# GpSimd's mask conversion moves from the head of its loop body to behind the normalised x

## The chip, the cores and the metric

The program runs on all eight cores of one Trainium2 chip. Each core computes the whole attention for the keys, values and queries of its copy of the batch (rotated, so that its own batches come first) and the second half, a product-key expert layer, for its own sixteen batches (8 of the 64 token tiles) alone. The cores exchange nothing. The metric is the device time of one execution in microseconds, that of the slowest core.

## The reference, cut to what matters

The input x has 128 batches of 64 tokens with 128 channels. The reference normalises x, attends with 16 heads of width 8 to a context of the same shape, adds the gated result to x, normalises again (z) and adds a gated expert layer.

```python
...
Q = (query @ W_q.T).reshape(b, q_len, NUM_HEADS, HEAD_DIM).transpose(0, 2, 1, 3)
K = (keys @ W_k.T).reshape(b, k_len, NUM_HEADS, HEAD_DIM).transpose(0, 2, 1, 3)
V = (values @ W_v.T).reshape(b, k_len, NUM_HEADS, HEAD_DIM).transpose(0, 2, 1, 3)
scores = jnp.einsum('bhqd,bhkd->bhqk', Q, K) * scale
...
scores = scores + bias
scores = jnp.where(mask[:, None, :, :] == 0, -jnp.inf, scores)
m = jnp.max(scores, axis=-1, keepdims=True)
e = jnp.exp(scores - m)
attn = e / (1.0 + jnp.sum(e, axis=-1, keepdims=True))
out = jnp.einsum('bhqk,bhkd->bhqd', attn, V)
...
x = x + jnp.tanh(g_xattn[0]) * _L0_xattn_ref(_layernorm(x, axis=-1), ctx_1024, ctx_1024, L0_xattn_W_q, L0_xattn_W_k, L0_xattn_W_v, L0_xattn_W_o, itok_BxS_8_8191, itok_BxS2_1_8191, mask_BxSxS2_if1)
x = x + jnp.tanh(g_ffn[0]) * _L0_ffn_ref(_layernorm(x, axis=-1), L0_ffn_gamma, L0_ffn_beta, L0_ffn_w_q, L0_ffn_keys, L0_ffn_key_in, L0_ffn_key_out)
```

The mask of 64 x 64 integers per batch is the input that the change is about: wherever it is 0, a large negative number is added to the score.

## The kernel before, in words

The tokens lie in 64 tiles of 128 (two batches of 64 tokens each), and four tiles form a group, so there are 16 groups. The attention is a software pipeline over 64 steps, one tile in each; every engine has its own list of instructions in program order, and waits on semaphores. Which engine does what for a group:

- SyncE issues all transfers. For each group it loads the context (line 370), writes q and k as pairs of 16-bit high and low parts to a buffer in DRAM (lines 375 and 380) and reads them back in another layout as the operands of the scores, in fourteen transfers of 64 to 128 KB (k at lines 390 and 395, q at line 404). Its list is strictly in order: in the loop body for index g stand the context of group g+3, the operands of group g+1, the write of q and k of group g+2, and, for even g, a load of mask and of x for two groups each (lines 366 and 361).
- TensorE transposes the normalised x (885), projects q (890), k (898) and v (907), and makes the scores: first the mask term (932), which multiplies the converted mask by a large negative diagonal, then the heads (938). It transposes the probabilities (948), multiplies them by v (963) and transposes z (918).
- VectorE takes the maxima of the scores (1310), subtracts them (1281), adds the attention to x, and makes the statistics for the two normalisations (1164).
- ScalarE evacuates, exponentiates and makes the high 16-bit parts of the context (700, 701), q (705) and k.
- GpSimd makes the roots of the variances from VectorE's statistics, the normalised x and z, the low 16-bit parts (what the high part leaves over) of context, q and k, and it converts the mask from 32-bit integers to 0 or 1 in 16 bits.

The change is in GpSimd's loop. One turn of it is called a pass here, counted by its loop index g from 0. A pass of index g does, in this order: the mask of group g+1 (`mask_term`, line 553); mean and variance from the statistics (`ln_variance`, 498 and 500); the root (`ln_root`, 509 to 518); the normalised x of group g+3 (`normalise_x`, line 526); the low part of the context of group g+3 (`c_low`, 547), that of q of group g+2 (`q_low`, 539); the normalised z of group g-2 (also line 526); and the low part of k of group g+2 (`k_low`, 543).

The waits around it: `mask_term(g + 1)` waits for the scores of group g-1 and the load of the mask, since it overwrites one of two buffers; `ln_variance(g + 1)` waits for VectorE's statistics, the last of which come in the first step of group g, after that step's scores; `c_low` waits for ScalarE's high part of the context. SyncE's write of q waits for `q_low`, its write of k for `k_low`, and all that stands behind these writes in its list waits with them. TensorE's scores of a group wait for the operands and for the mask of that group.

Of the kernel before, what the change touches and what calls it, by code (L numbers as in the profile page):

```python
# [31 lines left out]
NG = T // G4  # L32
# [42 lines left out]
def wait(eng, sem, value):  # L75

    if value > 0:
        eng.wait_ge(sem, value)
# [33 lines left out]
def gated_block(nc, x, ctx_T, kpos, mask_T, g_x, g_f, wq_T, wk_T, wv_T, wo_T, gamma, beta, w_ffn, keys_T,  # L112
# [10 lines left out]
    with es:  # L123
# [202 lines left out]
        def x_stats_at(g):  # L326

            return (g // 2, G4 * (g % 2)) if g < 4 else (g - 2, 0)
# [147 lines left out]
        def _(pool):  # L476
# [15 lines left out]
            def ln_variance(n):  # L492

                nonlocal ln_count
                par, sl = n % 2, ln_slots(n)
                wait(pool, stat1_ok, x_stats_by(n))
                wait(pool, stat2_ok, G4 * (n - 2))
                pool.tensor_scalar(ln_var[:, par, sl], ln_in[:, par, sl, 2], 4.0 / D, 4.0 * EPS, ALU.mult,  # L498
                                   ALU.add).then_inc(var_ok, 1)
                pool.tensor_scalar(ln_mean[:, par, sl], ln_in[:, par, sl, 1], -1.0, None, ALU.mult).then_inc(ln_step, 1)  # L500
                ln_count += 1

            def ln_root(n):

                nonlocal ln_count
                par, sl = n % 2, ln_slots(n)
                var, y, a = ln_var[:, par, sl], ln_pow[:, par, sl], ln_a[:, sl]
                pool.wait_ge(var_ok, n + 1)
                pool.tensor_tensor(y, var, minus_half.broadcast_to(list(var.shape)), ALU.pow).then_inc(ln_step, 1)  # L509
                pool.wait_ge(ln_step, ln_count + 1)  # L510
                ln_count += 1
                pool.tensor_tensor(a, y, y, ALU.mult).then_inc(ln_step, 1)
                pool.wait_ge(ln_step, ln_count + 1)
                pool.tensor_tensor(a, a, var, ALU.mult).then_inc(ln_step, 1)
                pool.wait_ge(ln_step, ln_count + 2)
                pool.tensor_scalar(a, a, -1.0, 3.0, ALU.mult, ALU.add).then_inc(ln_step, 1)
                pool.wait_ge(ln_step, ln_count + 3)
                pool.tensor_tensor(ln_rstd[:, par, sl], a, y, ALU.mult).then_inc(ln_step, 1)
                pool.wait_ge(ln_step, ln_count + 4)
                ln_count += 4  # L520

            def normalise(dst, g, at, some, done):
                n, slot = at
                for t in some:
                    i = slot + t
                    pool.tensor_scalar(dst[:, t, :], X[:, G4 * g + t, :], ln_mean[:, n % 2, i:i + 1],  # L526
                                       ln_rstd[:, n % 2, i:i + 1], ALU.add, ALU.mult).then_inc(done, 1)

            def normalise_x(g, some):
                wait(pool, x_T, g - 1)  # L530
                normalise(xnb[g % 2], g, x_stats_at(g), some, xn_ok)

            def normalise_z(g):
                wait(pool, z_T, g - 1)
                normalise(znb[g % 2], g, z_stats_at(g), range(G4), zn_ok)

            def q_low(g):
                pool.wait_ge(q_hi, g + 1)
                pool.tensor_tensor(QHL[:, 1], qF, QHL[:, 0], ALU.subtract).then_inc(q_sb, 1)

            def k_low(g):
                pool.wait_ge(k_hi, g + 1)
                pool.tensor_tensor(KHL[:, 1], kF, KHL[:, 0], ALU.subtract).then_inc(k_sb, 1)

            def c_low(g):
                pool.wait_ge(c_hi, g + 1)
                pool.tensor_tensor(cP[g % 2][:, 1], cT[g % 2], cP[g % 2][:, 0], ALU.subtract).then_inc(c_sb, 1)  # L547

            def mask_term(g):
                wait(pool, in_m[G4 * g // XPIECE], 16)  # L550
                wait(pool, scores_ok, G4 * (g - 1))
                n, at = divmod(G4 * g, XPIECE)
                pool.tensor_scalar(mb[g % 2], maskI[:, n % MASK_SLOTS, at:at + G4], 0.0, None, ALU.is_equal).then_inc(mask_ok, 1)
# [15 lines left out]
            def number_table(g):  # L569

                if 2 <= g < 2 + TABLE_PIECES:
                    v = slice((g - 2) * HI // TABLE_PIECES, (g - 1) * HI // TABLE_PIECES)
                    pool.iota(iota[:, v], pattern=[[1, HI // TABLE_PIECES], [0, PACK]], base=v.start, channel_multiplier=0,
                              allow_small_or_imprecise_dtypes=True).then_inc(iota_ok, 1)
                if g in (3 + TABLE_PIECES, 4 + TABLE_PIECES):
                    c = slice(0, NC // 2) if g == 3 + TABLE_PIECES else slice(NC // 2, NC)
                    pool.memset(planes[:, c], 0.0).then_inc(iota_ok, 1)

            for g in range(NG + 1):
                if g + 1 < NG:  # L580
                    mask_term(g + 1)
                if g >= 1:
                    if g <= 2:
                        pool.wait_ge(xn_first, 4 * (g + 1))
                    ln_variance(g + 1)
                    ln_root(g + 1)
                if g + 3 < NG:
                    normalise_x(g + 3, range(G4))
                    c_low(g + 3)
                if g + 2 < NG:  # L590
                    q_low(g + 2)
                if g >= 2:
                    normalise_z(g - 2)
                if g + 2 < NG:
                    k_low(g + 2)
                number_table(g)
# [973 lines left out]
```

## Time and profile before

| | us |
|---|---|
| median of three runs | 434.42 |
| lowest and highest of the runs | 431.12, 437.81 |
| the profiled execution | 432.67 |
| its span, first to last instruction of the slowest core | 430.8 |
| TensorE busy | 344.7 (80%) |
| VectorE busy | 363.7 (84%) |
| ScalarE busy | 258.8 (60%) |
| GpSimd busy | 211.0 (49%) |
| GpSimd, mask conversion (16) | 24.3 |

The span holds a start of about 44 us, the attention loop to about 285 us and the expert layer behind it. In the page's 40 slices TensorE is busy for nine tenths or more in nearly every slice of the attention loop, and GpSimd for four to eight tenths. A busy share alone says nothing of waits; for these the chain of waits and the waits themselves are read below. In these views PE is TensorE, PEld its weight load, DVE VectorE, ACT ScalarE, POOL GpSimd, SP SyncE, and SPq the queue on which SyncE issues transfers. AR and A are two large areas of SBUF in which most tiles lie, PS is PSUM.

### The profile page before, as it was taken

To read this page: it belongs to the slowest core of one execution; us is meant where nothing else is said; L and a number is where in the kernel's file an instruction comes from. 1 tells how busy PE (TensorE), PEld (TensorE's weight loads), DVE (VectorE), ACT (ScalarE), POOL (GpSimd) and SP (SyncE) were. 2 spreads that over 40 slices of the span, in tenths; PEclk is the share of its full clock that TensorE was granted. 3 is DMA by queue.
4 is the path that set the end of the run, shared out by engine and by line. 5 is a ranking of instruction groups with operands and counts; after the bars stand their busy time and mean duration, and the time that the engine had idled before them with its cause. 6 is when DMAs were issued, how large, how long until landed. Compare 5 with 4: busy or idle time off the path is not lost.

```text
span 430.8 us, 14740 instructions; the slowest of 8 cores (420.9 to 430.8 us)
## 1 busy us (share of the span) xinstructions
PE 344.7 (80%) x5782; PEld 282.2 (65%) x5782; DVE 363.7 (84%) x1131; ACT 258.8 (60%) x533; POOL 211.0 (49%) x394
## 2 busy tenths in 40 slices
PE   0455999989989999999999999989975032659985
PEld 0222787877877787887888878778652032538885
DVE  6543789888988999989999899966799999999962
ACT  2333988979968988978988886653644101312110
POOL 6750644866968866775796663322114644100000
PEclk9755999999999999999999999996998565657669
DMA  6547664574374373583544343700000000000000
GB/s 173 135 103 190 179 142 139 118 164 135 107 188 131 108 202 111 140 192 97 172 101 120 93 120 83 228 2 2 0 1 2 0 2 2 2 3 3 15 14 26
DMA packets 54485, 40.32 MB, mean 94 GB/s; under 512 B 7440, under 2 KB 46352, under 8 KB 54416
## 3 DMA queue, kind: packets, MB, share of 16 engines
q1 hardware_dynamic: 54416, 39.38, 35.1%
q8 instruction: 46, 0.75, 0.8%
q14 instruction: 23, 0.19, 0.2%
HBM read 29.92 MB, written 9.18 MB: 91 GB/s over the span
## 4 chain that ended last, share of the span: by engine, by line
DVE 27%; PE 18%; DMA 16%; POOL 12%; SPq 12%; issue 8%; ACT 5%; DVEq 0%; POOLq 0%; ACTq 0%
DMA AR<-in_ctx_T 7%; SPq L390 5%; DVE A L1379 5%; DVE AR L1454 5%; DMA AR<-q_d 4%; SPq L404 4%; POOL AR L526 4%; DMA k_d<-AR 3%; DVE AR L1441 3%; PE PS L948 2%; PE PS L963 2%; PE PS L1132 2%; DVE AR L1310 2%; POOL ln_pow L509 2%; DVE AR L1405 2%
## 5 line engine op out<-in xcount | busy, mean ns | idle before, releaser
L1310 DVE TENSOR_REDUCE AR<-PS 128x16 f32<-128x1024 f32 x64 | 78.0, 1219 | 26.9 <-PE PS L938 26.9
L778 ACT ACTIVATE AR<-PS 128x512 f32<-128x512 f32 x128 | 69.8, 600 | 29.6 <-PE PS L948 29.0
L1281 DVE TENSOR_TENSOR AR<-PS,AR 128x512 f32<-128x512 f32 x128 | 82.2, 684 | 1.2
L783 ACT ACTIVATE AR<-AR 128x512 f32<-128x512 f32 x128 | 74.2, 639 | 0.0
L963 PE MATMUL PS<-AR 128*64 128x18 f32 x2048 | 71.5, 213 | 0.6 <-issue 0.6
L948 PE MATMUL PS<-idf,AR 128*128 128x128 f32 x512 | 69.8, 280 | 0.0
L963 PEld LDWEIGHTS PS<-AR 128*64 128x64 f32 x2048 | 65.0, 138 | 4.7 <-issue 0.7
L948 PEld LDWEIGHTS PS<-idf,AR 128*128 128x128 f32 x512 | 56.3, 142 | 1.5
L526 POOL TENSOR_SCALAR AR<-X,ln_mean,ln_rstd 128x128 f32<-128x128 f32 x112 | 48.6, 449 | 1.6
L498 POOL TENSOR_SCALAR ln_var<-ln_in 128x8 f32<-128x8 f32 (+1 forms) x18 | 3.7, 207 | 70.7 <-DVE ln_in L1164 70.6
L932 PE MATMUL PS<-masked,AR 64*128 64x512 bf16 x128 | 28.1, 394 | 11.5 <-DMA AR<-q_d 10.7
L1379 DVE TENSOR_TENSOR A<-AR,iota 128x4096 f16<-128x4096 f16 x16 | 36.9, 2310 | 0.0
L867 ACT ACTIVATE AR<-PS 128x512 f16<-128x512 f32 x16 | 9.4, 594 | 41.2 <-PE PS L1113 41.2
L938 PEld LDWEIGHTS PS<-AR 64*128 64x128 f16 x1024 | 28.2, 113 | 6.4 <-issue 0.5
L1081 PE MATMUL PS<-idh,planes 128*128 128x128 f16 x80 | 8.4, 300 | 28.4 <-POOL planes L654 17.5
L932 PEld LDWEIGHTS PS<-masked,AR 64*128 64x128 bf16 x128 | 6.8, 93 | 36.2 <-issue 19.7
L938 PE MATMUL PS<-AR 64*128 64x64 f16 x1024 | 29.2, 196 | 0.0
L547 POOL TENSOR_TENSOR A<-AR,A 128x512 f16<-128x512 f32 x13 | 15.2, 1169 | 27.3 <-ACT AR L701 27.3
L1113 PEld LDWEIGHTS PS<-AR,A 64*128 64x128 f16 x1024 | 18.6, 114 | 14.4 <-DVE A L1379 12.4
L1113 PE MATMUL PS<-AR,A 64*128 64x16 f16 x1024 | 19.7, 176 | 9.8 <-DVE AR L1493 8.6
L1081 PEld LDWEIGHTS PS<-idh,planes 128*128 128x128 f16 x80 | 7.9, 141 | 29.4 <-POOL planes L654 18.3
L509 POOL TENSOR_TENSOR ln_pow<-ln_var,minus_half 128x8 f32<-128x8 f32 (+1 forms) x18 | 26.9, 1492 | 0.0
(143 smaller groups left out, 739.2 us busy)
## 6 DMA issues: line engine op xcount, KB each, us to landing
AR<-k_d SPq DMA_DIRECT2D x96, 64.0 KB, 3.1
AR<-q_d SPq DMA_DIRECT2D x96, 64.0 KB, 3.9
X<-in_x SPq DMA_DIRECT2D x8, 512.0 KB, 8.0
AR<-in_ctx_T SPq DMA_DIRECT2D x16, 256.0 KB, 6.0
AR<-in_mask_T SPq DMA_DIRECT2D x8, 512.0 KB, 6.3
k_d<-AR SPq DMA_DIRECT2D x16, 256.0 KB, 2.3
q_d<-AR SPq DMA_DIRECT2D x16, 256.0 KB, 2.8
AR<-kpos_d SPq DMA_DIRECT2D x16, 128.0 KB, 4.5
```

Source lines behind the costliest of these rows:

```text
L509: pool.tensor_tensor(y, var, minus_half.broadcast_to(list(var.shape)), ALU.pow).then_inc(ln_step, 1)
L526: pool.tensor_scalar(dst[:, t, :], X[:, G4 * g + t, :], ln_mean[:, n % 2, i:i + 1], ln_rstd[:, n % 2, i:i + 1], ALU.add, ALU.mult).then_in ...
L778: act.activation(e_sb[:, 512 * n:512 * n + 512], PS[:, 5 + n, :], ACT.Copy).then_inc(e_T_sb, 1)
L783: act.activation(e[:, 512 * n:512 * n + 512], e[:, 512 * n:512 * n + 512], ACT.Exp, scale=1.0 / SCORE).then_inc(probs, 1)
L932: pe.matmul(PS[:, 3 + n, :].rearrange("p (h k) -> p h k", k=S), mb[par][r, t], masked[r, r].unsqueeze(1).broadcast_to([64, HG, S]), start= ...
L938: last = pe.matmul(PS[:, 3 + n, S * h:S * h + S], Qp[par][r, h].rearrange("p c s t -> p (c s) t")[:, :, t], Kp[par][r, h, t], start=False, ...
L948: last = pe.transpose(PS[:, 5 + n, c * P:c * P + P], E[i % 2][:, 2 * p:2 * p + 2, :].rearrange("p h k -> p (h k)"), idf)
L963: last = pe.matmul(PS[64 * c:64 * c + 64, tail_bank(i // 2), at + 18 * p:at + 18 * p + 18], ET[i % 2][:, p, 64 * c:64 * c + 64], Vt[g % VB ...
L1113: last = pe.matmul(PS[:, 2 * (n % RING) + a, 2 * LO * t:2 * LO * t + 2 * LO], A[r, n % A_SLOTS, u, :, k], Bm[p % 2].rearrange("p u c l k - ...
L1281: dve.tensor_tensor(E[i % 2][:, hs, :], PS[:, 3 + n, :].rearrange("p (h k) -> p h k", k=S), rows(smax[:, hs], S), ALU.subtract).then_inc(s ...
L1310: dve.tensor_reduce(smax, PS[:, 3:5, :].rearrange("p b (h k) -> p (b h) k", k=S), AX.X, ALU.max).then_inc(max_ok, 1)
L1379: dve.tensor_tensor(A[:, n % A_SLOTS], of_unit(hi16[:, p], gi).unsqueeze(2).broadcast_to(shape), iota.unsqueeze(1).broadcast_to(shape), AL ...
```

## The change

One call moves. In every pass that converts a mask, GpSimd does so behind the normalised x and ahead of the low part of the context.

```diff
             for g in range(NG + 1):
-                if g + 1 < NG:
-                    mask_term(g + 1)
                 if g >= 1:
                     if g <= 2:
                         pool.wait_ge(xn_first, 4 * (g + 1))
@@
                     ln_root(g + 1)
                 if g + 3 < NG:
                     normalise_x(g + 3, range(G4))
+                if g + 1 < NG:
+                    mask_term(g + 1)
+                if g + 3 < NG:
                     c_low(g + 3)
                 if g + 2 < NG:
                     q_low(g + 2)
```

GpSimd's list for pass 10 and the start of pass 11, with the semaphores that each instruction waits for, before:

```order
L553 TENSOR_SCALAR AR<-AR 128x512 [waits scores_ok,in_m5]
L498 TENSOR_SCALAR ln_var<-ln_in 128x8 [waits stat2_ok,stat1_ok]
...
L526 TENSOR_SCALAR AR<-X,ln_mean,ln_rstd 128x128 [waits x_T,ln_step]
L526 TENSOR_SCALAR AR<-X,ln_mean,ln_rstd 128x128 x3
L547 TENSOR_TENSOR A<-AR,A 128x512 [waits c_hi]
L539 TENSOR_TENSOR AR<-AR 128x512 [waits q_hi]
L526 TENSOR_SCALAR AR<-X,ln_mean,ln_rstd 128x128 [waits z_T]
L526 TENSOR_SCALAR AR<-X,ln_mean,ln_rstd 128x128 x3
L543 TENSOR_TENSOR AR<-AR 128x512 [waits k_hi]
L553 TENSOR_SCALAR AR<-AR 128x512 [waits scores_ok,in_m6]
```

and the same place now:

```order
L498 TENSOR_SCALAR ln_var<-ln_in 128x8 [waits stat2_ok,stat1_ok]
...
L526 TENSOR_SCALAR AR<-X,ln_mean,ln_rstd 128x128 [waits x_T,ln_step]
L526 TENSOR_SCALAR AR<-X,ln_mean,ln_rstd 128x128 x3
L553 TENSOR_SCALAR AR<-AR 128x512 [waits scores_ok,in_m5]
L547 TENSOR_TENSOR A<-AR,A 128x512 [waits c_hi]
L539 TENSOR_TENSOR AR<-AR 128x512 [waits q_hi]
L526 TENSOR_SCALAR AR<-X,ln_mean,ln_rstd 128x128 [waits z_T]
L526 TENSOR_SCALAR AR<-X,ln_mean,ln_rstd 128x128 x3
L543 TENSOR_TENSOR AR<-AR 128x512 [waits k_hi]
```

Line 553 left the place ahead of the statistics (line 498) and stands now between the four instructions of the normalised x and line 547; the order of the rest is kept.

The second place is the end of pass 0 and the start of pass 1, before:

```order
L543 TENSOR_TENSOR AR<-AR 128x512 [waits k_hi]
L553 TENSOR_SCALAR AR<-AR 128x512 [waits scores_ok,in_m1]
L498 TENSOR_SCALAR ln_var<-ln_in 128x4 [waits stat1_ok,xn_first]
L500 TENSOR_SCALAR ln_mean<-ln_in 128x4
L509 TENSOR_TENSOR ln_pow<-ln_var,minus_half 128x4 [waits var_ok]
```

and now:

```order
L543 TENSOR_TENSOR AR<-AR 128x512 [waits k_hi]
L498 TENSOR_SCALAR ln_var<-ln_in 128x4 [waits stat1_ok,xn_first]
L500 TENSOR_SCALAR ln_mean<-ln_in 128x4
L509 TENSOR_TENSOR ln_pow<-ln_var,minus_half 128x4 [waits var_ok]
```

There the statistics follow the low part of k directly. The lists of the other four engines are unchanged.

## Rows read from the trace of the kernel before

**Rows 1.** Spans of the cores, first to last instruction, and mean granted clock.

```profile
core 0: 430.8 us, clock 0.877
...
core 6: 430.4 us, clock 0.893
```

**Rows 2.** Three of six two-pass stretches and the sum of the six: busy us by engine.

```profile
core 0: us, PE busy (x) PEld busy (x) DVE busy (x) ACT busy (x) POOL busy (x), PEclk, DMA share, GB/s
...
105.47:138.33 32.86, 30.66 (x557) 25.45 (x556) 28.89 (x51) 28.26 (x60) 26.77 (x40) 1.00 0.51 140
138.33:168.71 30.38, 30.38 (x556) 25.32 (x555) 28.90 (x51) 27.61 (x59) 22.38 (x38) 1.00 0.53 147
...
200.63:231.31 30.68, 30.46 (x556) 25.35 (x555) 28.90 (x51) 27.73 (x59) 22.42 (x38) 1.00 0.49 132
sum 189.86, PE 183.19 PEld 153.00 DVE 173.12 ACT 165.43 POOL 137.33; mean PE 30.53 PEld 25.50 DVE 28.85 ACT 27.57 POOL 22.89
```

**Rows 3.** Chain of waits, core 0, around pass 10: start us, us, what.

```profile
204.01 1.74 POOL AR L526 x4
205.75 1.15 POOL A L547
...
209.74 1.14 POOL AR L543
...
210.94 2.22 DMA k_d<-AR
...
221.87 5.05 DMA AR<-q_d
...
226.97 0.39 PE PS L932 x2
```

**Rows 4.** Chain of waits, core 0: line 547 in four other passes.

```profile
77.29 1.16 POOL A L547
...
110.60 1.15 POOL A L547
...
117.13 9.35 DMA AR<-in_ctx_T
...
173.84 1.14 POOL A L547
...
236.44 1.14 POOL A L547
```

**Rows 5.** Waits of SyncE's queue: us in total, times, longest us.

```profile
SPq L78 <- POOL AR L543: 26.2, 13, 2.5
...
SPq L78 <- POOL AR L539: 10.7, 11, 1.6
```

**Rows 6.** Line 553, the mask: duration ns min/median/max, starts, forms.

```profile
L553 POOL TENSOR_SCALAR AR<-AR x16: 1486/1519/1537, 17.9 to 253.6; 128x512 bf16<-128x512 int32 x16
```

**Rows 7.** GpSimd in order of time: start us, us, line, [idle before, releaser].

```profile
94.76 1.15 POOL L547 TENSOR_TENSOR A<-AR,A 128x512 f16<-128x512 f32 x1 [1.42 <-ACT AR L701]
...
190.03 1.17 POOL L547 TENSOR_TENSOR A<-AR,A 128x512 f16<-128x512 f32 x1 [0.99 <-ACT AR L701]
...
210.83 1.52 POOL L553 TENSOR_SCALAR AR<-AR 128x512 bf16<-128x512 int32 x1
215.83 0.20 POOL L498 TENSOR_SCALAR ln_var<-ln_in 128x8 f32<-128x8 f32 x1 [3.48 <-DVE ln_in L1164]
```

**Rows 8.** Scores of pass 8's group: SyncE's q loads, TensorE's start, landing times.

```profile
155.28 4.54 SPq L404 DMA_DIRECT2D AR<-q_d  x6
...
164.37 0.10 PEld L932 LDWEIGHTS PS<-masked,AR 64*128 64x128 bf16 x2 [0.76 <-issue]
...
226.96 0.10 PEld L932 LDWEIGHTS PS<-masked,AR 64*128 64x128 bf16 x2 [1.04 <-DMA AR<-q_d]
...
DMA to landing us min/median/max: 2.2/3.9/5.9
```

**Rows 9.** Chain of waits, core 6: line 547, first and last of three.

```profile
77.27 1.17 POOL A L547
...
234.00 1.15 POOL A L547
```

**Rows 10.** Two stretches at the loop's start: columns as in rows 2.

```profile
28.00:36.00 8.00, 0.13 (x1) 0.00 (x0) 2.36 (x9) 2.27 (x6) 1.75 (x5) 0.50 0.52 153
...
44.00:72.00 28.00, 27.61 (x485) 21.98 (x485) 23.97 (x39) 26.29 (x56) 13.74 (x19) 1.00 0.64 159
```

## The prediction

> **What bounds the kernel now.** I read first the spans of the cores: core 0 ends last at 430.8 us, core 6 is 0.4 us behind it [rows 1]. The profiled execution took 432.67 us as a whole, so 1.87 us lie around the span; the three timed runs lie between 431.12 and 437.81 us with a median of 434.42 us, 1.75 us above the profiled one.
>
> Next I cut the attention loop of core 0 at the moments where GpSimd starts a pass (its instruction of line 498), two passes at a time. A pair of groups takes 30.38 us where TensorE is busy for all of it (passes 6 to 8), 30.68 us in passes 10 to 12 and 32.86 us in passes 4 to 6 [rows 2]. TensorE is therefore nearly the bound, but not everywhere: something makes it wait for 0.2 to 2 us in a pair.
>
> The chain of waits says what. Around pass 10 it runs along GpSimd's list, from the normalised x (204.01) over the low part of the context (line 547, 205.75), then q, the normalised z and k (line 543, 209.74), into SyncE's write of k to DRAM (210.94), on to the q loads for the group two later (the last lands after 5.05 us) and into that group's scores on TensorE at 226.97 [rows 3]. Those scores feed the statistics that start pass 12. So there is a loop over two groups: a pass of GpSimd, the trip of q and k through DRAM, scores, a pass of GpSimd. In core 0 the same tail of a pass is on the chain five times: passes 2, 4, 8, 10 and 12, each time with line 547 directly behind the normalised x (passes 2, 4, 8 and 12 in [rows 4], pass 10 in [rows 3]). From passes 4 and 8 the chain leaves through the context load that SyncE issues behind the write of k, 9.35 us long after pass 4 [rows 4], and not through q; the length of GpSimd's tail counts there just the same.
>
> SyncE's own waits agree: it stood 13 times for GpSimd's low part of k, 26.2 us, and 11 times for that of q, 10.7 us [rows 5]. The tail of GpSimd's list is what SyncE's queue waits for in nearly every pass.
>
> **Where the mask stands now.** One mask conversion (line 553) lasts 1.486 to 1.537 us, 1.519 in the median [rows 6]. It starts right behind the low part of k, at 210.83 at the head of pass 11, ends at 212.35, and GpSimd then idles 3.48 us until VectorE's statistics come [rows 7]. At the head of the list the mask is free: it lies in a wait that no earlier start of GpSimd could shorten.
>
> **What the change moves.** One instruction per pass, no DMA, no added or removed work; the waits of the mask (scores of the group before, its load) are met already where it now stands, since the statistics ahead of it come after those scores. Passes go by the loop index.
>
> Pass 0: mask and normalised x change places ahead of a wait for the context on which GpSimd sits anyway: 0. Pass 1: statistics and normalised x come up to 1.5 us earlier, the mask fills part of the long wait ahead of line 547: 0. The place that the mask leaves at the head of the later passes is taken by the tail of the pass before, which ends 1.52 us later; nothing is gained there.
>
> Passes 2, 4, 8, 10 and 12: the mask now sits between the normalised x and line 547, which start back to back on the chain. Each pays the whole 1.52 us: 5 x 1.52 = **7.6 us**. Queued behind the mask on GpSimd are the low parts of context, q and k and the normalised z; behind the first of them waits TensorE's projection, behind q and k SyncE, with the next group's fourteen operand loads and the next context load in its queue.
>
> Passes 6 and 7: the stretch from 138 to 169 us was TensorE's own. For the scores at 164.37 the six q loads were issued from 155.28 on, the last at about 159.2, and with the median landing of 3.9 us [rows 8] they were in at about 163.1, an estimate: 1.2 us of slack. A pass that is 1.52 us longer uses that up and adds **0.3 us**; were the slack nothing it would add 1.5.
>
> Passes 3, 5 and 9: line 547 waited for ScalarE's high part of the context, 1.42 us in pass 3 and 0.99 us in pass 9, the first and the last of these three [rows 7]; the mask falls into that wait. What is left over, some tenths to 0.5 us, is in the other, odd loop over two groups, which was not the last. Pass 13 ends in time for SyncE, which is still issuing loads; pass 14 has no low parts. Both 0.
>
> The moved mask also comes later to TensorE: it ends some 6.6 us into a pass (5.1 us from line 498 at 231.31 [rows 2] to line 547 at 236.44 [rows 4], plus 1.5), while the next group's scores start some 11 us into it (pass 11 starts at 215.83 [rows 7], the scores at 226.97 [rows 3]). That wait does not appear.
>
> **Sum:** 7.6 + 0.3 = 7.9 us over 432.67, so 440.6 for that execution, and **442.3 us** beside the median of 434.42, a ratio of 1.018. Bounds: the loop over two groups lets at most six passes (2, 4, ... 12) be on one chain, 6 x 1.52 = 9.1 us. From below, a pair that only the new loop bounds would take 30.68 + 1.52 = 32.2 us, six of them 193.2, against the 189.86 us that passes 2 to 14 take now: if all the DMA stalls of the long pairs hid under the new wait, 3.3 us would be left. The stalls are on the same chain as the passes, so I stay near the upper end. On core 6 the chain holds three such tails (first and last in [rows 9]), at least 4.6 us more there as well.
>
> A page would price the mask otherwise. The Trainium skill, "GPSIMD Engine Reference", section "Elementwise — side-by-side cycle accounting", gives 769 ns for 512 elements in a tight one-input loop. By it the five passes would cost 3.8 us and not 7.6. The trace shows 1.519 us for this integer compare into bfloat16, twice that, and the measurement decides.
>
> **Rivals.**
> First, **the context takes over and nothing is lost (not slower).** The wait for ScalarE ahead of line 547 is in some passes already [rows 7]. If context loads came later in the even passes too, by more than the mask's 1.52 us, the mask would lie in that wait everywhere and the passes would be paced as now: 0 to 1 us, 433 to 435 us. It decides from the point where the high part of the context ends over 1.5 us behind the normalised x. For it: the load issues behind k, and SyncE's queue is full. Against it: in passes 2, 4, 8, 10 and 12 line 547 shows no wait at all, and a later k shifts load and pass alike. A gain would need the earlier statistics of pass 1 to release somebody, and nobody waits for them. Chance 0.17.
>
> Second, **the delay spreads.** A later k makes SyncE's loads collide differently: the context load takes 9.35 us behind the x and mask loads [rows 4], and a context landing late stops ScalarE, then TensorE. If the odd loop joins in, because passes 3, 5 and 9 pay too and each of six pairs loses another 1.0 us of landing (half the 2.0 us by which q lands later at its slowest, 5.9 us, than in the median [rows 8]), that is 9.1 + 6.0, about 15 us: 449 to 450 us. Chance 0.12.
>
> Third, **TensorE's clock falls in the loop.** While TensorE waited for its first operands the granted clock was 0.50, which is 1.2 GHz, and from 44 us on 1.00, 2.4 GHz, with TensorE busy 27.61 of 28 us [rows 10]. The Trainium skill, "TensorE: Matmul & The Clock Gate", section "What's actually happening", says likewise that idleness lowers the clock and activity releases it. Pauses of the kind that the change makes longer are about 1 us now [rows 8], and the clock stayed at 1.00 over all pairs [rows 2]; a group at half clock would cost about another 15 us: 457 us. Chance 0.05.
>
> That the change does nothing is excluded: GpSimd's list shows the mask in its new place.
>
> **The numbers.** Forecast (five to six passes pay) 0.66, rivals 0.17, 0.12, 0.05. What a measurement can tell from no change is about 2%, 8.7 us here, and my sum lies just beneath it; the runs shown spread by 1.5%, so of the forecast's 0.66 I give 0.26 to slower and 0.40 to within. With 0.10 of the second rival, 0.05 of the third and 0.02 of the first, slower gets 0.43; faster 0.03 (runs' spread under the first rival); within 2% the rest, 0.54. The range takes the lower bound of 3.3 us less the runs' spread, and reaches to the second rival: 434 to 450 us.
>
> **What would show it.** In the changed profile line 553 follows line 526 and lasts 1.52 us; the wait ahead of line 498 is no longer interrupted by line 553 and grows only as much as a pass does, some 0.7 us; line 547 in passes 2, 4, 8, 10 and 12 starts about 6.6 us behind line 498, not 5.1; pairs of passes take 32 us and more and none 30.4; TensorE's waits for q loads at line 932 become more and longer; the tail after the loop (similarities, experts) keeps its length. I am wrong if line 547 waits for ScalarE in the even passes (then the first rival holds), if pairs stay at 30.4 us, or if the granted clock in the loop leaves 1.00.

## The result

The changed kernel takes 444.8 us in the median of ten runs (439.17 to 451.1); the kernel before, run beside it on the same chips, 434.45 us (430.27 to 438.02). The ratio is 1.0174, with a 95% interval from 1.0124 to 1.0223: slower, clear of the noise, by about 7.6 us and a little less than 2%. Ratios, here and below, and means over several executions leave out the disturbed executions, in which one die of the chip ran clearly longer than the other or the time lay over 1.5% above the fastest, so a ratio need not be the quotient of two medians. Forecast were 442.3 us and a ratio of 1.018.

The total is as forecast, but the loss does not lie where the sum put it. Spans of the cores in the profiled execution of the changed kernel:

```profile
core 0: 433.2 us, clock 0.890
...
core 6: 442.0 us, clock 0.876
```

Core 0, which the sum was made for, was last at 430.8 us [rows 1] and is only 2.4 us longer now. Core 6 came up from 430.4 and sets the time of this execution. From pass 14 to the end both take about as long as before (170.6 and 170.4 us from that pass's line 498, before 169.6 and 170.9), so the loss is in the loop.

Core 6 is an example and not the cause. Of 13 executions of the changed kernel it ended last in three, core 3 in three, core 4 in three, and cores 0, 1, 5 and 7 in one each. Over the executions the mean of the eight spans is 433.3 us, while the kernel before has 428.6 in the first series of the experiments below: an average core loses some 4.7 us, and the core that happens to be last loses more.

**Core 0.** The chain of waits around pass 10 of the changed kernel (start us, us, what), to be laid beside [rows 3]:

```profile
203.06 1.74 POOL AR L526 x4
204.80 1.49 POOL AR L553
206.28 1.13 POOL A L547
...
210.24 1.14 POOL AR L543
...
211.44 2.29 DMA k_d<-AR
...
222.17 4.63 DMA AR<-q_d
...
226.85 0.39 PE PS L933 x2
```

The mask now lies on the chain between the normalised x and line 547 and costs its 1.5 us there. The chain holds five such tails on core 0 and six on core 6. Counted from line 498 (200.63 before, 199.66 now), the write of k leaves 11.78 us into the pass, not 10.31: 1.47 us later, the whole mask. But the scores start after 27.19 us, not 26.34: 0.85 us later. Of the 0.62 us in between, 0.20 went because the last q load left only 1.27 us later (22.51 us into the pass, before 21.24; one issue at line 390 took 1.30 us instead of 1.58), and 0.42 because that load landed after 4.63 us, not 5.05.

Two-pass stretches of the changed kernel on core 0 (columns as in [rows 2]), passes 4 to 6, 6 to 8, 10 to 12, and the sum from pass 2 to 14:

```profile
102.77:136.06 33.29, 30.69 (x557) 25.41 (x554) 28.88 (x51) 28.35 (x60) 26.72 (x40) 1.00 0.52 138
136.06:167.18 31.12, 30.52 (x558) 25.47 (x556) 28.93 (x51) 27.80 (x59) 22.40 (x39) 1.00 0.52 143
...
199.70:231.21 31.51, 30.45 (x557) 25.33 (x554) 28.88 (x51) 27.75 (x59) 22.35 (x39) 1.00 0.46 127
...
sum 192.38, PE 182.94 PEld 152.51 DVE 172.10 ACT 164.58 POOL 136.34; mean PE 30.49 PEld 25.42 DVE 28.68 ACT 27.43 POOL 22.72
```

The stretch that TensorE alone had bounded, 30.38 us [rows 2], takes 31.12; that of passes 10 to 12 grew from 30.68 to 31.51, while the one that was already long grew from 32.86 to 33.29. The sum is 192.38 us. Cut at the same instruction, line 498 of passes 2 and 14, the kernel before has 189.04 (the last stretch of [rows 2] was cut 0.82 us later, hence 189.86 there). So core 0 lost 3.3 us. Pair by pair, from passes 2 to 4 on, the differences are -0.8, 0.4, 0.7, 0.6, 0.8 and 1.6 us. The largest, in passes 12 to 14, holds a wait of TensorE for q of 2.14 us, behind which core 0's own clock is 0.95 in that pair.

The late mask itself makes nobody wait: in the views of all eight cores no engine's wait ends with line 553.

**Core 6.** Its stretches of passes 2 to 4, 4 to 6 and 10 to 12, and the sum, same columns:

```profile
71.96:111.02 39.06, 35.08 (x573) 28.39 (x568) 29.23 (x51) 28.96 (x62) 23.55 (x39) 0.87 0.52 122
111.02:146.00 34.98, 32.01 (x556) 26.68 (x554) 28.95 (x51) 28.23 (x60) 26.77 (x40) 0.95 0.47 127
...
210.42:241.60 31.18, 30.42 (x554) 25.29 (x553) 28.92 (x51) 27.59 (x59) 22.39 (x38) 1.00 0.44 127
...
sum 199.63, PE 187.75 PEld 155.95 DVE 172.51 ACT 165.70 POOL 136.39; mean PE 31.29 PEld 25.99 DVE 28.75 ACT 27.62 POOL 22.73
```

The sum is 12.3 us more than before (187.4). The first two stretches stand out, and with them the granted clock (behind POOL's count): 0.87 and 0.95, where it was 1.00 in every stretch of every core in the profiled execution before. The chain of waits of core 6 in that first stretch shows how it began:

```profile
84.60 0.45 SPq L361
...
85.10 10.97 DMA AR<-in_ctx_T
...
96.09 0.03 ACT A L701
...
97.24 0.48 ACT AR L706
97.72 0.50 ACT AR L708
...
98.27 1.12 PE PS L886 x4
...
102.17 1.90 PE PS L949 x8
...
108.14 0.87 PE PS L949 x8
```

SyncE issues the context load last, behind the mask and x loads. It landed 10.97 us later, at 96.07. The same load in the kernel before, from core 6's chain:

```profile
83.82 8.13 DMA AR<-in_ctx_T
```

Counted from line 498 of pass 2 (71.96 now, 72.11 before) the load was issued 1.43 us later, nearly the whole mask, and took 2.84 us longer to land: 4.27 us together. The slow landing is not the change's doing in general. Over the eight cores the median landing of a context load lies between 5.5 and 6.0 us now and between 5.7 and 6.2 before, the longest on any core is 11.1 now and 11.0 before. What changed on every core is that the loads start later. ScalarE's list is in order: its evacuations of q stand behind the high part of the context (line 701), and TensorE's transposes of x (line 886) behind those. The idle time in front, from the two engines' lists in order of time:

```profile
96.09 0.63 ACT L701 ACTIVATE A<-AR 128x512 f16<-128x512 f32 x1 [4.89 <-DMA AR<-in_ctx_T]
98.27 1.12 PE L886 MATMUL PS<-idf,AR 128*128 128x128 f32 x4 [3.02 <-ACT AR L708]
```

Issued 1.43 us earlier, the same slow load would have stopped TensorE for some 1.6 us and not 3.02, an estimate. TensorE's work and clock in four stretches of 8 us around the stop:

```profile
90.00:98.00 8.00, 4.29 (x75) 0.92 0.64 149
98.00:106.00 8.00, 7.74 (x70) 0.50 0.56 151
106.00:114.00 8.00, 8.00 (x143) 0.94 0.33 71
114.00:122.00 8.00, 8.00 (x145) 1.00 0.27 83
```

After 3.02 us without work TensorE ran at 0.50, which is 1.2 GHz, and did 70 matmuls in 8 us where it does 145 at 1.00: the same eight transposes of line 949 took 1.90 us and, at full clock, 0.87. For the 573 matmul records of passes 2 to 4 it needed 35.08 busy us, while core 0 needed 31.28 at a clock of 1.00 (its first stretch, 32.52 us long). In passes 4 to 6 there is a second such stop (2.98 us at 135.58) and 32.01 busy us against 30.69. By the sums, 4.8 of the 7.25 us between the two cores are slower matmuls (187.75 busy us against 182.94); the other 2.4 us are idle time.

It is not core 6's alone. In the changed kernel the clock is below 1.00 in nine of the 48 two-pass stretches, on six of eight cores (0.86 to 0.95); in the one profiled execution before it was so in none. That it was none may be luck of that execution: three kernels of the experiments that lose no time that can be measured (e2, e6, e9) have three, five and three such stretches. The sums from pass 2 to 14 average 185.6 us over the cores before (183.2 to 189.0) and 194.1 now (188.9 to 199.6). They roughly follow ScalarE's waits for contexts: these last 9.4 us in all on core 4, whose loop is the shortest, and 17.8 on core 6, whose loop is the longest; before, no core had more than 11.5.

SyncE's waits in the changed kernel, core 0 (us in total, times, longest), as in [rows 5]:

```profile
SPq L78 <- POOL AR L543: 27.4, 13, 2.5
SPq L78 <- POOL AR L539: 17.9, 10, 3.1
```

Its wait for k's low part grew from 26.2 to 27.4 us, that for q's from 10.7 to 17.9 [rows 5].

### The profile page after: what moved, and what is told of

Its sections match the earlier page's. It is cut to its first block, busy times and chain, and to the rows that moved or that the text cites. A ratio compares the mean times of both kernels' runs of the same rounds, so it can differ in the third digit from the quotient of the medians.

```text
span 442.0 us, 14738 instructions; the slowest of 8 cores (426.9 to 442.0 us)
## 1 busy us (share of the span) xinstructions
PE 347.5 (79%) x5782; PEld 283.4 (64%) x5782; DVE 364.0 (82%) x1131; ACT 259.5 (59%) x533; POOL 212.0 (48%) x394
## 4 chain that ended last, share of the span: by engine, by line
DVE 27%; PE 26%; DMA 16%; POOL 12%; SPq 8%; issue 7%; ACT 4%; DVEq 0%; POOLq 0%; ACTq 0%
DMA AR<-in_ctx_T 9%; PE PS L964 5%; DVE A L1380 5%; PE PS L949 5%; DVE AR L1455 5%; POOL AR L526 4%; SPq L390 3%; DMA q_d<-AR 3%; DVE AR L1442 3%; SPq L404 2%; DMA k_d<-AR 2%; PE PS L1133 2%; PE PS L933 2%; POOL AR L553 2%; DVE AR L1406 2%
## 5 line engine op out<-in xcount | busy, mean ns | idle before, releaser
L779 ACT ACTIVATE AR<-PS 128x512 f32<-128x512 f32 x128 | 69.8, 600 | 31.8 <-PE PS L949 31.5
L949 PE MATMUL PS<-idf,AR 128*128 128x128 f32 x512 | 71.4, 284 | 1.0 <-issue 1.0
L949 PEld LDWEIGHTS PS<-idf,AR 128*128 128x128 f32 x512 | 57.4, 144 | 2.7 <-issue 1.2
L933 PE MATMUL PS<-masked,AR 64*128 64x512 bf16 x128 | 29.0, 400 | 11.5 <-DMA AR<-q_d 10.4
L1114 PE MATMUL PS<-AR,A 64*128 64x16 f16 x1024 | 19.8, 176 | 12.5 <-DVE AR L1494 10.5
```

Source lines behind the costliest of these rows:

```text
L779: act.activation(e_sb[:, 512 * n:512 * n + 512], PS[:, 5 + n, :], ACT.Copy).then_inc(e_T_sb, 1)
L933: pe.matmul(PS[:, 3 + n, :].rearrange("p (h k) -> p h k", k=S), mb[par][r, t], masked[r, r].unsqueeze(1).broadcast_to([64, HG, S]), start= ...
L949: last = pe.transpose(PS[:, 5 + n, c * P:c * P + P], E[i % 2][:, 2 * p:2 * p + 2, :].rearrange("p h k -> p (h k)"), idf)
L1114: last = pe.matmul(PS[:, 2 * (n % RING) + a, 2 * LO * t:2 * LO * t + 2 * LO], A[r, n % A_SLOTS, u, :, k], Bm[p % 2].rearrange("p u c l k - ...
```

## The experiments

The theory after the result (**A**): what counts is how long GpSimd's pass runs from the normalised x to the low part of k, since SyncE's list, with the operand loads and the next context load, stands behind that; and what it costs beyond 1.5 us a pass comes by late contexts that stop TensorE and lower its clock (**H**). The rivals: the late low part of the context (**B**), more work on GpSimd as such (**D**), and others named with the runs. All ratios are to the kernel before on the same chip, with 95% intervals. The kernel before had medians of 438.0 us in the first series (e1 to e4), 435.8 in the second (e5 to e8) and 439.3 in the third (e9 to e11, on another chip), so ratios are compared, not times. The mean of the eight core spans over the executions scatters less than the slowest core: the kernel before has 428.6, 428.2 and 428.2 us in the three series. Diffs are against the changed kernel; that e2, e4, e9 and e11 put the mask back to the head is not shown in them.

### Where in the pass the mask stands

e1 puts it behind line 547, so that the context's low part is early again and k's still late:

```diff
-                if g + 1 < NG:
-                    mask_term(g + 1)
                 if g + 3 < NG:
                     c_low(g + 3)
 ...
                     normalise_z(g - 2)
+                if g + 1 < NG:
+                    mask_term(g + 1)
                 if g + 2 < NG:
                     k_low(g + 2)
```

> The mask stands between the normalised z and the low part of k: the low parts of context and q are on time again, only k is 1.52 us late. Theory A (the tail of GpSimd's pass up to k's low part sets SyncE's queue, wherever in it the mask stands): nearly the whole loss of the change comes back, 438 to 443 us, ratio 1.01 to 1.02 to the kernel before; SyncE's wait for line 543 grows by about 1.5 us a pass. Theory B (the loss comes from the late low part of the context, for which TensorE's projections wait): 434 us, ratio 1.00.

Measured: 443.29 us, 1.0102 [0.9987, 1.0216]. The interval holds both answers: inconclusive. e10 is the same kernel once more.

> e1 again, with more rounds, since its interval held both theories. Theory A: ratio 1.010 to 1.018 to the kernel before, near the change; theory B (the late low part of the context is what costs): 1.000 to 1.003.

Measured: 446.98 us, 1.0271 [1.0196, 1.0346]. That is above the range expected under A as well, which stays unexplained; it was another chip than e1's. The mean core has 433.4 us in e1 and 436.2 in e10, against 433.3 with the change. An early low part of the context saves nothing; B falls. The sums from pass 2 to 14 average 195.5 us, and the clock is below 1.00 on five cores.

e2 puts the mask back to the head and adds, in the last 13 passes that have a mask, a second conversion into a scratch tile there; e3 has the same extra conversion in the new place. Both add work that the reference does not need.

```diff
+                if g >= 3:
+                    wait(pool, extra, g - 3)
+                    pool.tensor_scalar(scratch, maskI[:, n % MASK_SLOTS, at:at + G4], 0.0, None, ALU.is_equal).then_inc(extra, 1)
                 pool.tensor_scalar(mb[g % 2], maskI[:, n % MASK_SLOTS, at:at + G4], 0.0, None, ALU.is_equal).then_inc(mask_ok, 1)
```

> The mask stays at the head of the pass as in the kernel before, and from the fourth conversion on it is done a second time there, into a tile that nobody reads: 13 times 1.52 us more work for GpSimd. Theory A: the idle time ahead of the statistics (3.5 us, in two passes 1.3 and 1.8 us) takes it, ratio 1.00 to 1.005, 434 to 437 us. Theory D (GpSimd's work as such is too long for a pass): half of 13 x 1.52 us, ratio 1.02, 444 us.

Measured: 438.74 us, 1.0017 [0.9947, 1.0086]: 13 conversions more, and no loss that can be measured. GpSimd waits for the statistics there anyway. D, with its 1.02, falls.

> The mask stands where the change puts it and, from the fourth conversion on, is done a second time there, into a tile that nobody reads. Theory A: the loss of the change doubles or more, 449 to 455 us, ratio 1.035 to 1.045, since each pass on the chain pays another 1.52 us. Rival E (the context, which comes through ScalarE, takes over and hides what is added): the loss stays near that of the change, 442 us, ratio 1.02.

Measured: 457.89 us, 1.054 [1.0435, 1.0646]. That is more than the 1.035 to 1.045 expected under A. The second 1.5 us costs twice the first (5.4% in all against 1.7%). The sums average 207.4 us, TensorE stops at the transposes of x for up to 4.47 us, and the clock falls in many stretches on every core: a price that rises, as under H.

### Which passes pay

e5 has the mask in the new place for even g alone, e6 for odd g alone (the diff is e5's; in e6 the two remainders are swapped):

```diff
+                if g + 1 < NG and g % 2 == 1:
+                    mask_term(g + 1)
                 if g >= 1:
 ...
-                if g + 1 < NG:
+                if g + 1 < NG and g % 2 == 0:
                     mask_term(g + 1)
```

> Only the passes of even index convert the mask in the new place, the odd ones at the head as before. Theory A with its loop over two groups (an even pass feeds an even pass, and the context load behind an even pass is slow because the mask and x loads stand ahead of it): most of the loss of the change, ratio 1.010 to 1.017 to the kernel before. Rival F (every pass counts alike): half of it, ratio 1.008.

Measured: 444.83 us, 1.0169 [1.0068, 1.027].

> Only the passes of odd index convert the mask in the new place. Theory A: the odd passes wait for the context in front of line 547 in many groups, which hides the mask, and behind an odd pass the context load has no mask or x load ahead of it: ratio 1.000 to 1.006. Rival F: half of the loss, ratio 1.008.

Measured: 437.78 us, 1.0028 [0.9938, 1.0117]. Both intervals still hold F's 1.008; the core spans decide. The mean core has 434.8 us in e5 and 427.8 in e6, beside 428.2 in the kernel before: the even passes hold the whole loss, the odd ones none that can be measured. In an even pass SyncE puts the mask and x loads between the write of k and the context load; in an odd pass it does not.

### The tail shortened

e4 keeps the mask at the head and lets the low parts of q and k go first, normalised z and the context's low part last. e7 has that order with the mask in its new place, ahead of q and k; the diff is e7's.

```diff
                 if g + 1 < NG:
                     mask_term(g + 1)
+                if g + 2 < NG:
+                    q_low(g + 2)
+                if g + 2 < NG:
+                    k_low(g + 2)
+                if g >= 2:
+                    normalise_z(g - 2)
                 if g + 3 < NG:
                     c_low(g + 3)
-                if g + 2 < NG:
-                    q_low(g + 2)
-                if g >= 2:
-                    normalise_z(g - 2)
-                if g + 2 < NG:
-                    k_low(g + 2)
```

> The mask stays at the head; the low parts of q and k come directly behind the normalised x, then the normalised z, and the low part of the context last. Theory A: k is ready about 2.9 us earlier (1.17 us for the context's part and 1.74 us for z move behind it), SyncE's loads start earlier, pairs of passes fall from 30.4 to 33.3 us to TensorE's 30.4 us: 427 us, ratio 0.98 to 0.99. Theory B (the context's low part is what is waited for): it is 4 us later, the projections wait, ratio above 1.00, 436 us or more.

Measured: 427.92 us, 0.9813 [0.9726, 0.99], the lowest ratio of all. GpSimd's list in time order, e4, core 0:

```profile
195.38 1.74 POOL L526 TENSOR_SCALAR AR<-X,ln_mean,ln_rstd 128x128 f32<-128x128 f32 x4
197.08 1.17 POOL L539 TENSOR_TENSOR AR<-AR 128x512 f16<-128x512 f32 x1
198.22 1.16 POOL L543 TENSOR_TENSOR AR<-AR 128x512 f16<-128x512 f32 x1
...
201.07 1.15 POOL L547 TENSOR_TENSOR A<-AR,A 128x512 f16<-128x512 f32 x1
202.20 1.51 POOL L553 TENSOR_SCALAR AR<-AR 128x512 bf16<-128x512 int32 x1
```

k's low part ends 2.3 us behind the normalised x (before 5.1, changed 6.6). Two of its two-pass stretches on core 0 and the sum:

```profile
131.27:161.67 30.40, 30.39 (x557) 25.34 (x554) 28.87 (x51) 27.63 (x58) 22.38 (x39) 1.00 0.52 148
...
192.07:222.45 30.38, 30.36 (x556) 25.31 (x553) 28.85 (x51) 27.63 (x58) 22.37 (x39) 1.00 0.48 133
...
sum 182.20, PE 182.03 PEld 152.34 DVE 172.14 ACT 164.94 POOL 136.51; mean PE 30.34 PEld 25.39 DVE 28.69 ACT 27.49 POOL 22.75
```

TensorE is busy for 182.03 of 182.20 us: the loop is TensorE's own, on nearly all cores, and the clock is 1.00 everywhere. The context's low part comes some 4 us later here, once more against B.

> As e4 (low parts of q and k directly behind the normalised x, context's part last), but with the mask behind the normalised x as in the change. k is then ready 1.4 us earlier than in the kernel before and 1.5 us later than in e4. Theory A: with that slack the mask costs little, ratio 0.982 to 0.992 to the kernel before, 0 to 3 us above e4. Rival G (the mask in that place costs its 1.52 us a pass whatever stands behind it): the loss of the change on top of e4, ratio 0.995 to 1.000.

Measured: 430.7 us, 0.9896 [0.9812, 0.998]. The interval reaches into G's range, but the loops speak against G: with a tail of 3.8 us instead of 2.3 their sums stand at 182.3 to 185.3 us, where e4 has 182.2 to 184.0, and the clock stays at 1.00. Most of the mask's 1.5 us a pass is hidden here by TensorE's own time.

The runs in order of that tail (from the end of the normalised x to the end of k's low part, from GpSimd's rows; for e1 and e10 that of the change, whose instructions are only in another order), with the mean core span over the executions and the number of two-pass stretches, of 48, with a clock below 1.00 in the profiled one:

| kernel | tail, us | ratio | mean core, us | low clock |
|---|---|---|---|---|
| e4, q and k first | 2.3 | 0.981 | 422.3 | 0 |
| e7, the same with the mask ahead | 3.8 | 0.990 | 423.6 | 0 |
| before | 5.1 | 1 | 428.6, 428.2, 428.2 | 0 |
| e2, two masks at the head | 5.1 | 1.002 | 428.3 | 3 |
| changed | 6.6 | 1.017 | 433.3 | 9 |
| e1; e10 | 6.6 | 1.010; 1.027 | 433.4; 436.2 | 7; 14 |
| e3, two masks in the tail | 8.1 | 1.054 | 446.6 | 30 |

### The context load taken out of the way

If H is the whole of what lies beyond the core's own loop, an early context load should give it back. e8 issues the next context load directly behind the write of k, ahead of the mask and x loads; e9 does the same to the kernel before, e11 to e4:

```diff
-                if g + 3 < NG:
-                    load_ctx(g + 3)
+                if g == 0:
+                    load_ctx(3)
 ...
                     k_to_dram(g + 2)
+                if g + 4 < NG:
+                    load_ctx(g + 4)
                 if g % 2 == 0:
```

> The changed kernel with one edit in SyncE's list: the next context load is issued directly behind the write of k, ahead of the mask and x loads of even groups (0.9 us and two 512 KB transfers less in front of it). Theory H (a large part of the loss is that a late k makes the context late after even passes, ScalarE stops, TensorE idles for 2.5 us or more and its granted clock falls): no clock below 1.00 in the loop, and half of the loss or more comes back, ratio 1.000 to 1.010 to the kernel before. Theory A in its narrow form (only the loads of q and k matter): the loss stays, ratio 1.015 to 1.02.

Measured: 438.49 us, 1.0022 [0.9899, 1.0145].

> The kernel before with e8's edit alone: the next context load goes ahead of the mask and x loads, the mask stays at the head. If e8 gave back the change's own loss, this kernel gains little over the kernel before, whose clock in the loop stayed at 1.00: ratio 0.993 to 1.000, and the change in e8's order still costs 0.3 to 1% against it. Rival I (the order of the loads is worth the same in either kernel, and e8 only hides the loss behind another gain): ratio 0.980 to 0.988, 1.5% below e8.

Measured: 436.83 us, 1.0031 [0.994, 1.0122], a little above the range expected. So the edit is worth nothing in the kernel before, I falls, and the remaining cost of 0.3 to 1% did not show. e8's interval excludes 1.0174, but overlaps that of the changed kernel between 1.0124 and 1.0145, and it rests on only two executions, with a mean core of 431.1 and 427.0 us; in the profiled one of the two about half of the loss in the loop came back. A large part came back, then; whether all of it did is not shown. ScalarE's waits for the context on core 6 fell from 17.8 to 6.6 us, and no stop of TensorE of 0.9 us or more ends with ScalarE's line for q any more. That much is H. But that the clock then stays up was wrong: it still falls on five cores, now behind q loads. In e9, with the mask at the head, it falls on three, on two of them behind q loads (stops of 2.45 and 2.83 us). Core 6 of e8, from the chain of waits and from TensorE's list in order of time:

```profile
99.30 6.38 DMA AR<-q_d
```

```profile
105.73 0.10 PEld L935 LDWEIGHTS PS<-masked,AR 64*128 64x128 bf16 x2 [5.63 <-DMA AR<-q_d]
```

TensorE itself stood for 4.81 us there. The load's 6.38 us are slow but not new: the slowest in the kernel before took 6.7 us, on core 3. The delay that k's low part brings into SyncE's list is still there, and now meets the slow landings of q instead of those of the context; that the one follows from the other is argued, not shown. The loop's sums average 190.1 us over the cores, halfway between the 185.6 of the kernel before and the 194.1 of the changed one.

> e4 (low parts of q and k first) with e8's order of the loads, mask at the head. Pairs of passes in e4 stand at 30.4 us, TensorE's own time, on seven of eight cores, so theory A expects nothing more: ratio 0.978 to 0.985 to the kernel before, within 0.4% of e4.

Measured: 431.82 us, 0.9946 [0.9873, 1.0019], which missed. Nothing is gained over e4, where TensorE was busy all the time already. The mean core, 424.4 us, is near e4's 422.3; it is the last core that is late. In the profiled run seven cores have about e4's loop (182.2 to 184.9 us) and core 7 has 188.8, with this in TensorE's list:

```profile
203.31 0.62 PE L966 MATMUL PS<-AR 128*64 128x18 f32 x9 [1.83 <-issue]
203.86 1.97 PE L951 MATMUL PS<-idf,AR 128*128 128x128 f32 x8
```

It stopped for 1.83 us in the middle of a row of 32 matmuls, with nothing in the profile to wait for, and ran at half clock behind it. e4 has one such stop (1.5 us, core 6) without a fall of the clock. What causes these stops was not settled.

## Why the forecast was right, and where it was not

- **Mask free at the head: right.** e2 doubles it there at no cost that can be measured.
- **On the chain behind the normalised x, in even passes: right.** Five tails on core 0 with line 553 in them, six on core 6; line 547 starts 6.6 us behind line 498 and shows no wait in any even pass from 2 on, on any core. On core 0 they are not the five that I named: pass 2 left the chain and pass 6 came onto it. e5 and e6 separate the even passes from the odd.
- **The odd passes, the first two and the last ones at nothing: right** as far as can be measured. e6 lost nothing, and pass 2 starts at 70.5 us in the mean of the cores, before at 71.3.
- **5 x 1.52 us for core 0, near the upper end: too large.** Core 0 lost 3.3 us. I had named this figure as the bound from below, but it came from the sum of 189.86 with its last stretch cut too long; with 189.04 that bound is 4.2 us, and core 0 lost less. The mask delays k's write by 1.47 us, but the scores by 0.85 us, and in stretches that had stalls by less (32.86 to 33.29). I had argued that the stalls lie on the same chain and so would stay; they shrank instead. TensorE's waits for q loads ahead of the scores became longer (20.2 us, before 17.4), but not more (10, before 12). Nor do pairs settle at 32.2 us: three of core 0's six stand at 31.1 to 31.5.
- **The clock stays at 1.00 in the loop: wrong.** I gave it 0.05 and a price of 15 us. It fell on six cores, at 3.8 us and 1.3 us of slower matmuls for the two stops of core 6. I had read the pauses of the kernel before as about 1 us; it has longer ones, up to 1.98 us on core 6, and one on core 0 by the very path that stops core 6 now, from TensorE's list before:

```profile
128.68 0.66 PE L885 MATMUL PS<-idf,AR 128*128 128x128 f32 x4 [1.60 <-ACT AR L707]
```

  It stands behind the context load of 9.35 us [rows 4]. The clock stayed at 1.00 there; with another 1.5 us, such a pause is about as long as the two of core 6, 3.02 and 2.98 us, behind which it fell. The sign that I had named for being wrong, a granted clock below 1.00 in the loop, is there.
- **Another core takes over: not weighed.** I added "at least 4.6 us" for core 6 and no more. In this execution two missed sizes nearly cancel: 4.6 us too much on core 0, and some 7 us on core 6 that the sum did not have. That the total of 442.3 us came out close is luck: the sum priced one core, and the time is that of whichever core ends last.
- **First rival (context hides the mask): fell.** In even passes line 547 never waits; in odd passes of seven cores, 3 and 5 of core 6 among them, it still does.
- **Second rival (loads collide, a late context stops ScalarE, then TensorE): this is the path** by which core 6 lost time, though not by loads that land later in general, not through the odd loop, and at less than its 15 us. So part of the second and third rival happened together, at a smaller price than either.
- **The mask's duration: right.** Line 553 lasts 1.517 us in the mean of 16 in its new place. The Trainium skill, "GPSIMD Engine Reference", section "Elementwise — side-by-side cycle accounting", has 769 ns for 512 elements in a tight loop; the measurement of this integer compare is twice that, and it decides.

The prediction counts fourteen operand loads for a group; the lists show thirteen, six of k, one of key positions and six of q. Nothing in its sum hangs on that.

What remains open: how much of the 7.6 us is the clock and how much the waits that lower it, since no run held the clock up with the waits in place; and why the same load lands in 3 us at one time and in 11 at another.

## What to carry to other kernels

Where an engine's list ends in the work that an in-order transfer queue waits for, the time from the start of that work to its end sets the pace: put there first what the queue needs (here q and k, 0.981), and let everything with a later reader fill the wait at the head. A sum on the core that ends last gives the price only as long as it stays last, and here the last core differs from one execution to the next; look over all the cores and executions for the slack in a late load. A delay of 1.5 us is absorbed in part by a loose chain. It costs several times itself where it comes together with a slow landing and stops the matmul engine long enough for the clock to fall.

## What the hardware showed that was not expected

- TensorE's clock falls in a loop in which it is busy for over nine tenths (187.75 of 199.63 us on core 6). After stops of 2.1 to 3.0 us on cores 0, 1, 5, 6 and 7 stretches at a lower clock follow, 1.2 GHz in the one shown above. The Trainium skill, "TensorE: Matmul & The Clock Gate", section "What's actually happening", says that idleness lowers the clock and activity releases it; the trace agrees, with 0.50 behind a stop of 3.02 us and 1.00 again from 114 us on. The length of one stop does not decide it alone: in the changed kernel core 3 kept 1.00 behind a stop of 2.81 us and core 2 behind 1.81 us, while core 4 fell behind 1.57 us and core 5 behind 1.38 us.
- Context loads of one size (256 KB) land at very different times, before the change as much as after it. On core 6 of the changed kernel, from issue to landing (before: 2.8, 6.0 and 10.5):

```profile
DMA to landing us min/median/max: 2.7/5.8/11.0
```

  The four loads for which ScalarE stopped in the loop (issued at 85.10, 124.17, 159.16 and 192.58) are those behind the mask and x loads; the ones of the odd passes, without these in front, never made it wait.
